# Attention preparation spread over more bodies: token LayerNorm in bodies 1 to 3, token rounding in bodies 4 and 5

### Which function is being tuned?

```python
x = x + tanh(g_xattn) * xattn(layernorm(x), ctx)      # layernorm with eps 1e-5
# inside xattn, for each row b of 8:
ln_out = _ln(hidden, ln_w, ln_b)                      # a second LayerNorm
xq = fp8(bf16(clip(ln_out / in_scale, -448, 448)))    # four scales: q, qx, k, v
q, qx, k, v = (xq * in_scale) @ w.T * w_scale         # 8 groups, 2 query heads each
kx, vx = ctx @ w_kv_x.T                               # ctx: 1601 x 256 per row
out = softmax(q k') v ; xout = softmax(qx kx') vx
x = x + tanh(g_ffn) * ffn(layernorm(x))
```

### Which lines change?

The token LayerNorm of the next row is advanced at steps 4, 6, 10 and 12 of bodies 1, 2 and 3, instead of at every step from 5 on of body 1. The magnitudes of the first half of the tokens are taken at step 8 of body 4 and those of the second half at step 8 of body 5, with GpSimd's part at steps 9 and 11 of the same body; before, both halves were in body 5 (magnitudes at steps 7 and 10, GpSimd at 8, 9, 11 and 12). The context's low halves are computed one 128-row chunk at a time: the first part at steps 10 and 12 of body 5 (before: whole at 13), the second at steps 4 and 7 of body 6 (before: whole at 6), where ScalarE's high halves move from step 4 to step 2. Job XA1 moves from step 3 to step 4 of body 6.

```diff
              7: ["KV1", "SP1"], 8: ["MX1", "KV2"], 9: ["OT", "MX3"], 10: ["NS"], 11: ["KV3"], 12: ["KV4", "MX6", "MX5"],
              13: ["MX2", "MX7"], 14: ["KV5", "NC"]}
 PROJECT_JOBS = ("SP0", "SP1", "KV0", "KV1", "KV2", "KV3", "KV4", "KV5")
-ROUND_JOBS = {1: ["XA0"], 3: ["XA1"]}
+ROUND_JOBS = {1: ["XA0"], 4: ["XA1"]}
 OUTPUT_JOBS = {10: ["PJ0"], 11: ["PJ1"]}
 PREP_JOBS = 25
 ROW_JOBS = G * (PREP_JOBS + 1) + 4
...
         half = b * (ROW_JOBS // 2)
         n = at
         for g in range(1, G):
-            proj, prep, phase_a = not (last and g >= G - 2), not (last and g == G - 1), not last and g == G - 3
-            engine.body(b, g, Jobs(half, n), prep=prep, proj=proj, phase_a=phase_a)
+            proj, prep = not (last and g >= G - 2), not (last and g == G - 1)
+            engine.body(b, g, Jobs(half, n), prep=prep, proj=proj)
             n += len(sum(body_jobs(True, prep, proj, True, proj and g == G - 2, False), []))
         return half, n
 
...
 
         EXP_CREDIT = 2
         PIECE_HI_STEP, PIECE_LO_STEP = 5, 6
-        CTX_STEPS = {G - 3: (0, 9, 13), G - 2: (1, 4, 6)}
+        CTX_STEPS = {G - 3: (0, 9, (10, 12)), G - 2: (1, 2, (4, 7))}
+        TOKEN_BODIES, TOKEN_STEPS = (1, 2, 3), (4, 6, 10, 12)
+        MAG_BODIES, MAG_STEP, ROUND_STEPS = (4, 5), 8, (9, 11)
         SCALE_STEPS = {12: (0, 4), 13: (4, 9), 14: (9, 10)}
         DVE_LO = 8
         POOL_LO = NT - DVE_LO
...
                 self.ap, self.pp = g % 2, 1 - g % 2
                 self.pair = b * (G // 2) + g // 2
                 self.row = b + 1 if g >= G - 2 else b
+                self.more = not (isinstance(b, int) and b == B - 1)
 
             def kv_home(self, j):
 
...
                         nc.scalar.activation(piece_hi[:], piece[:], ACT.Copy).then_inc(piece_hi_done, 1)
                     if proj and k in SCALE_STEPS:
                         self.scale_self(*SCALE_STEPS[k])
-                    if attend and proj and g in CTX_STEPS and k == CTX_STEPS[g][1] and (phase_a or g == G - 2):
+                    if attend and self.more and g in CTX_STEPS and k == CTX_STEPS[g][1]:
                         self.split_ctx(CTX_STEPS[g][0])
 
             def tail(self, b, jobs):
...
         SELF_CHAIN = {8: 7, 9: 5, 10: 2, 11: 99}
         LATE_CHAIN_STEP = 3
         Q_STEPS = 2
-        MAG_STEPS = (7, 10)
         EARLY_STEPS, LATE_STEPS = 1 + (MOMENT_STEPS - RSQRT_STEPS) + 1 + RSQRT_STEPS, 1 + RSQRT_STEPS
         STAT_STEPS = EARLY_STEPS + LATE_STEPS
         class DVE(Body):
...
                 dve, base, n = self.dve, (self.b + 1) * (2 * ST) + 2 * st, [0]
                 if not (isinstance(self.b, int) and self.b < 0 and st == 0):
                     dve.wait_ge(rq_done, (self.b + 1) * ST + st)
-                if not self.early() and st == 0:
+                if not self.early():
                     dve.wait_ge(ro_done, self.at)
 
                 def wait(ins):
...
                 self.magnitudes(yo[:], wait).then_inc(ro_mag, 1)
                 assert n[0] == Q_STEPS
 
-            def split_ctx(self, part):
+            def split_ctx(self, part, c):
                 c0, c1 = CTX_PARTS[part]
-                self.dve.wait_ge(ctx_hi_done, (self.b + 1) * len(CTX_PARTS) + (part + 1))
-                nc.vector.tensor_tensor(ctx_lo[:, :, c0:c1], ctx_in[:, :, 0:c1 - c0], ctx_hi[:, :, c0:c1], ALU.subtract)\
-                    .then_inc(ctx_split, 1)
+                if c == 0:
+                    self.dve.wait_ge(ctx_hi_done, (self.b + 1) * len(CTX_PARTS) + (part + 1))
+                last = nc.vector.tensor_tensor(ctx_lo[:, c, c0:c1], ctx_in[:, c, 0:c1 - c0], ctx_hi[:, c, c0:c1], ALU.subtract)
+                if c == CK - 1:
+                    last.then_inc(ctx_split, 1)
 
             def body(self, b, g, jobs, attend=True, prep=True, proj=True, ot=True, phase_a=False, pj=False):
                 self.index(b, g)
                 self.pj = b - 1
                 first = phase_a and not attend
-                normed = first or (g == 1 and not (isinstance(b, int) and b == B - 1))
-                tokens = self.norm_tokens() if normed else iter(())
+                if first or g == TOKEN_BODIES[0]:
+                    self.tokens = self.norm_tokens() if self.more else iter(())
                 steps = body_jobs(attend, prep, proj, ot, proj and g == G - 2, pj)
                 if first:
-                    for _ in tokens:
+                    for _ in self.tokens:
                         pass
                     for st in range(ST):
                         self.token_magnitudes(st)
                     for part in range(len(CTX_PARTS)):
-                        self.split_ctx(part)
+                        for c in range(CK):
+                            self.split_ctx(part, c)
                 for k, names in enumerate(steps):
                     if k == 0 and attend and ot:
-                        if proj and g == G - 2:
-                            self.dve.wait_ge(rq_done, (b + 1) * ST + ST)
+                        if self.more and g - 1 in MAG_BODIES:
+                            self.dve.wait_ge(rq_done, (b + 1) * ST + (MAG_BODIES.index(g - 1) + 1))
                         self.round_outputs(self.at - 1)
                     if attend and k % 2 == 1:
                         self.low(k + 1)
...
                         for _ in range(SELF_CHAIN.get(k, 0)):
                             if next(self.chain, "done") == "done":
                                 break
-                    if attend and k >= 5:
-                        next(tokens, None)
-                    if attend and phase_a and k in MAG_STEPS:
-                        self.token_magnitudes(MAG_STEPS.index(k))
-                    if attend and proj and g in CTX_STEPS and k == CTX_STEPS[g][2] and (phase_a or g == G - 2):
-                        self.split_ctx(CTX_STEPS[g][0])
+                    if attend and g in TOKEN_BODIES and k in TOKEN_STEPS:
+                        next(self.tokens, None)
+                    if attend and self.more and g in MAG_BODIES and k == MAG_STEP:
+                        self.token_magnitudes(MAG_BODIES.index(g))
+                    if attend and self.more and g in CTX_STEPS and k in CTX_STEPS[g][2]:
+                        self.split_ctx(CTX_STEPS[g][0], CTX_STEPS[g][2].index(k))
                 if attend:
-                    assert next(tokens, None) is None
+                    if g == TOKEN_BODIES[-1]:
+                        assert next(self.tokens, None) is None
                     self.take_outputs(1, g)
                 if first:
                     self.dve.wait_ge(slots_cleared, 16)
...
                 self.job("PJ1", jobs)
 
 
-        ROUND_STEPS = {8: (0,), 9: (1,), 11: (2,), 12: (3,)}
         LATE_NORM_STEP, KEY_STEP = 5, 13
 
         class Pool(Body):
...
                     if attend and k == PIECE_LO_STEP:
                         pool.wait_ge(piece_hi_done, self.at + 1)
                         nc.gpsimd.tensor_tensor(piece_lo[:], piece[:], piece_hi[:], ALU.subtract).then_inc(piece_lo_done, 1)
-                    if attend and phase_a and k in ROUND_STEPS:
-                        for n in ROUND_STEPS[k]:
-                            self.round_tokens(n // 2, n % 2)
+                    if attend and self.more and g in MAG_BODIES and k in ROUND_STEPS:
+                        self.round_tokens(MAG_BODIES.index(g), ROUND_STEPS.index(k))
                     for name in names:
                         jobs.step()
 
```

### Where does the old version spend its time?

The page is one execution under the profiler, slowest core; times in us unless marked ns, Lnnn a source line. Parts: engine busy times, 40 slices in busy tenths (PEclk is TensorE's granted clock), DMA queues, the critical chain, the costliest instruction groups (busy, mean ns, idle before and its releaser), DMA issues. The chain is left out here.

```text
span 3539.1 us, 82210 instructions
## 1 busy us (share of the span) xinstructions
PE 2889.8 (82%) x27075; PEld 2116.4 (60%) x27075; DVE 2882.7 (81%) x7473; ACT 2333.7 (66%) x6380; POOL 1317.4 (37%) x1438
## 2 busy tenths in 40 slices
PE   0778888787878888787878888787879888998687
PEld 0456666565656666565656666565656666666455
DVE  6688987888878987888878987888978988887533
ACT  2567776676757776676757776676757767776232
POOL 4124443344424443344433443344433433444211
PEclk9899999999999999999999999999999999999799
DMA  5000001000000001000000001000000000000612
GB/s 204 31 9 18 18 27 36 10 18 27 20 25 18 18 27 36 9 18 27 20 25 18 18 27 36 10 18 27 21 25 18 18 27 24 17 18 14 193 60 81
DMA packets 83404, 115.51 MB, mean 33 GB/s; under 512 B 7328, under 2 KB 67616, under 8 KB 82208
## 3 DMA queue, kind: packets, MB, share of 16 engines
q1 hardware_dynamic: 81440, 105.86, 9.4%
q0 software_dynamic: 1536, 4.20, 0.4%
HBM read 83.54 MB, written 26.49 MB: 31 GB/s over the span
## 5 line engine op out<-in xcount | busy, mean ns | idle before, releaser
L1154 POOL TENSOR_TENSOR p_lo<-p_f,p_hi 128x512 f16<-128x512 f32 x448 | 540.0, 1205 | 1611.4 <-ACT p_hi L767 1611.2
L658 PE MATMUL o_ps<-v_hi,p_hi 128*128 128x129 f16 (+1 forms) x3840 | 725.4, 226 | 110.2 <-DVE p_lo L997 80.5
L660 PE MATMUL o_ps<-v_hi,p_lo 128*128 128x129 f16 (+1 forms) x3840 | 721.8, 225 | 0.0
L659 PE MATMUL o_ps<-v_lo,p_hi 128*128 128x128 f16 (+1 forms) x3840 | 721.3, 224 | 0.0
L711 ACT ACTIVATE raw_k<-work 128x256 f32<-128x256 f32 (+1 forms) x448 | 164.6, 367 | 678.1 <-PE work L568 677.4
L766 ACT ACTIVATE p_f<-score 128x512 f32<-128x512 f32 (+1 forms) x960 | 576.6, 601 | 25.6 <-PE score L639 18.1
L767 ACT ACTIVATE p_hi<-score 128x512 f16<-128x512 f32 (+1 forms) x960 | 583.1, 607 | 0.0
L568 PE MATMUL work<-wkv_hi,ctx_hi 128*128 128x256 f16 (+1 forms) x1664 | 465.9, 280 | 109.9 <-DVE selfT_lo L906 66.2
L919 DVE TENSOR_REDUCE mx<-work 128x1 f32<-128x834 f32 x512 | 510.0, 1015 | 15.1 <-PE work L588 13.9
L997 DVE TENSOR_TENSOR p_lo<-p_f,p_hi 128x512 f16<-128x512 f32 (+1 forms) x512 | 477.2, 932 | 48.9 <-ACT p_hi L767 37.5
L658 PEld LDWEIGHTS o_ps<-v_hi,p_hi 128*128 128x128 f16 (+1 forms) x3840 | 384.8, 100 | 173.3 <-DVE p_lo L997 91.4
(11 more groups left out here) (260 smaller groups left out, 6788.7 us busy)
## 6 DMA issues: line engine op xcount, KB each, us to landing
smooth<-inv_smooth SPq DMA_DIRECT2D x64, 256.0 KB, 3.4
piece<-in_w_experts SPq DMA_DIRECT2D x64, 216.0 KB, 3.1
w_split<-piece_hi SPq DMA_DIRECT2D x64, 108.0 KB, 2.7
w_split<-piece_lo SPq DMA_DIRECT2D x64, 108.0 KB, 3.0
ctx_in<-in_ctxT SPq DMA_DIRECT2D x8, 833.0 KB, 4.5
w_stage<-in_w_self SPq DMA_DIRECT2D x8, 768.0 KB, 7.1
ctx_in<-in_ctxT SPq DMA_DIRECT2D x8, 768.0 KB, 4.5
ew_hi<-w_split SPq DMA_DIRECT2D x1, 6048.0 KB, 25.1
```

Source lines behind the costliest of these rows:

```text
L658: nc.tensor.matmul(o, ph, v_hi[0:r, ap, k, :], start=first and j in (0, 3), stop=False, skip_group_check=True)
L659: nc.tensor.matmul(o[:, 0:D], ph, v_lo[0:r, ap, k, :], start=False, stop=False, skip_group_check=True)
L660: last = nc.tensor.matmul(o, pl, v_hi[0:r, ap, k, :], start=False, stop=final, skip_group_check=True)
L1154: nc.gpsimd.tensor_tensor(p_lo[0:r, m % RING, :], p_f[0:r, m % RING, :], p_hi[0:r, m % RING, :], ALU.subtract).then_inc(plo_pool, 1)
```

### What were the times without the change?

| what | value |
|---|---|
| measured time, median of 3 runs | 3532.77 us (3529.56 to 3535.08) |
| profiled execution, its own time | 3540.98 us |
| profiled execution, span | 3539.1 us |
| granted TensorE clock, mean | 0.956 |
| TensorE (PE) busy | 2889.8 us, 82% |
| VectorE (DVE) busy | 2882.7 us, 81% |
| ScalarE (ACT) busy | 2333.7 us, 66% |
| GpSimd (POOL) busy | 1317.4 us, 37% |
| DVE, subtraction p_lo (L997), 512 times | 477.2 us, mean 932 ns |
| DVE, context low halves (L1031), 128x1666, 8 times | 22.6 us, mean 2829 ns |
| DVE, scaled tokens rq (L851), 16 times | 19.5 us, mean 1217 ns |

### What was predicted before the run?

VectorE was taken to set the pace where the change acts. Between sums of 4 and about 15 us less per row it took 8, in seven rows 56 us, nothing elsewhere: 3477 us, range 3435 to 3522 us.

### Did it help?

The kernel now needs 0.99% less time.

The changed kernel takes 3498.39 us (median of 3 runs, 3493.42 to 3500.33) against 3532.77 us: 34.4 us less, ratio 0.9901, 95% interval 0.9878 to 0.9923. Timed once more on another occasion beside the kernel before, it took 3492.60 us (4 runs) against 3535.29 us, ratio 0.9876, interval 0.9860 to 0.9893. It is about 1.0 to 1.2% faster.

What follows compares the result with a forecast made beforehand.

Steps and rivals of the forecast that it cites:

- The forecast's 8 us a row: Chosen gain per row where the change acts, 56 us in seven rows, with nothing gained elsewhere.
- The smaller sum: Bodies 1 to 5: each keeps 4.8 us of idle VectorE, about 248.5 us against 252.5, 4 us less per row.
- the LayerNorm's 14.65 us: Token LayerNorm on VectorE: ten portions of about 1.5 us, four to body 1, four to body 2, two to body 3.
- the larger sum: Filled bodies: half the idle time takes up the new portions, TensorE stays at full clock; about 15 us less per row.
- The clock's part: Loaded stretches: TensorE's granted clock falls from 1.00 to 0.92 and 0.90; same matmuls cost about 6 us more in body 1.
- The prediction's condition: In the about 15 us case, TensorE stays at the full clock for want of waits above 3 us.
- the rounding in body 4: One magnitude goes to body 4, which was put at about 46 us against 44.00 for a plain body.
- The context pieces and XA1: The 2.8 us context subtraction becomes two halves; SP0 follows XA1 by one step, which may cost 1 us per row.
- The strongest way to the other side: Portions delay TensorE fully in bodies 2 to 4, clock falls there: 3 us more per row, 3554 us; slower 0.10.

### Why was the prediction right, and where its terms were off?

- **The outcome.** (A body is one of the 64 iterations of the attention, eight to a row; a plain one takes 44.0 us. A portion is one of the ten parts in which the token LayerNorm is worked off.) Forecast were 3477 us, 56 us less, in a range of 3435 to 3522 us; measured were 3498.39 us, 34.4 us less. The direction and the range hold. The forecast's 8 us a row were a choice between a sum of 4 us and one of about 15; they came out as 5.5 us (398.1 to 392.6, by the profiles).
- **The main cause** is the token LayerNorm leaving body 1. With that part alone, and the kernel otherwise as before, the time fell from 3531.01 to 3490.06 us, 41 us; bodies 1 to 3 fell from 148.4 to 141.6 us and the rest of the row did not move. (Seven rows of that are 48 us and not 41, since the profiled executions lay 8.2 us above and 5.1 us below the medians.)
- **Two errors of about 4.5 us a row cancelled, and that is luck.** The smaller sum, with 4.8 us of idle VectorE time kept in each body, had bodies 1 to 3 go from 149.5 to 147 us and bodies 4 and 5 from 103 to 101.5, 4 us less. Measured were 148.4 to 141.4, which is 4.5 us better, and 105.7 to 108.5, which is 4.3 us worse.
- **The first mis-sized term is the LayerNorm's 14.65 us.** VectorE's idle time was forecast well: by the windows of row 1 it stayed 4.9, 4.1 and 4.5 us in bodies 1 to 3 of the changed kernel, so it took up next to nothing, and the larger sum, in which half of it did, is wrong. What shrank is VectorE's busy time. Above the 39.23 us of a plain body the portions took 4.86, 3.22 and 2.32 us, 10.4 in all; 0.9 us of the 14.65 was the bound of the window, the rest is mostly operations that had stood still beside GpSimd's. So a portion has no fixed price: the ten took 8.5 us over two bodies clear of step 8 and 12.2 us over the same two with one of each at step 8.
- **What counts is where the portions stand; whether they fill two bodies or three does not.** The prediction reckoned with idle time that each body has to give. With the ten portions over two bodies and one portion of each at step 8, beside the norm chain (VectorE's row of small dependent operations that normalise the queries and keys), the time was 3521.77 us; with that one at step 14 it was 3487.10 us, beside 3492.60 us over three bodies. TensorE waited 3.3 us for VectorE's low half (the subtraction p_lo, which the product with the values needs) in body 1 with step 8 in use, and 0.7 us without. The kernel before had a portion at every step from 5 on, so also at step 8, and there TensorE waited 3.2 us for the same low half. Its longest wait, 4.5 us, ended right behind a maximum that VectorE started at 629.86 us, after the portion of step 5 (624.64 to 629.74 us, which holds the two-element operation of 2.08 us). In row 1 the stretch with the first of these waits gave 4.1 us of body 1's 11.8, that with the second 4.5 us, and the rest of the body 3.2; bodies 2 and 3 took 4.5 us back. So step 8 alone is not the cause, and how much mere crowding cost, ten portions in one body, was not measured.
- **The clock's part is small but not shown to be nothing.** The prediction counted the fall of TensorE's granted clock as a cost. In body 1 of the changed kernel it made none: 48.7 us at 0.96 and at 1.00, with TensorE busy 41.6 and 40.0 us of them, so that idle time was left to take it up. In body 1 of the kernel before, rows at 0.92 took 60.4 us and rows at 0.94 took 58.9, and in body 5 of the changed kernel rows at 0.89 took 59.2 and rows at 0.94 took 57.6. Which of the two, clock or length, brought the other there is open. The prediction's condition, no waits above 3 us for a full clock, does not hold either: body 1 had 0.96 with no wait above 1.9 us.
- **The second mis-sized term is the rounding in body 4.** It was put at 2 us above a plain body (46), from its three VectorE operations; it measured 6.2 us (50.2). GpSimd's two operations, 2.5 and 2.2 us, and the low halves that queue between and behind them hold up the norm chain: four VectorE operations took 5.6 us, and 1.2 us once GpSimd's rounding worked on 8 columns of 1024, and that kernel took 3466.53 us, body 4 47.0 us. Body 5 was forecast at 3.5 us below its stretch before; it fell by 3.4 us (61.7 to 58.3). So bodies 4 and 5 together lost 2.8 us where 1.5 us of gain were reckoned. The timed totals neither confirm nor exclude this loss: the ratios are 0.9901 and 0.9876 for the change, 0.9873 with both roundings left in body 5.
- **The context pieces and XA1** were allowed a cost of 1 us a row. With them added to the LayerNorm part, the ratio went from 0.9888 to 0.9873, inside the intervals, and the row from 391.1 to 390.6 us: nothing.
- **The strongest way to the other side** was that portions delay TensorE in full in bodies 2 to 4, and that the clock falls there too. The first half came nearly so: for 3.2 and 2.3 us of VectorE work bodies 2 and 3 became 2.5 and 2.0 us longer, and body 4 6.2. The clock stayed at 1.00 in bodies 2 and 3 and fell to 0.93 to 0.97 in body 4. What was missing in that account is body 1, which became 11.5 us shorter.

### What carries over to other kernels?

When two engines are nearly balanced, the step at which side work stands can matter more than over how many iterations it is spread: here one portion a body, moved by six steps, was worth 34.7 us, while two bodies or three made no difference that could be measured. Put side work where no item that the other engine waits for stands behind it, and look at that engine's longest single wait. Price a GpSimd operation not only by its own length but by the VectorE operations that run beside it; a two-element operation that lasts 2 us, ending when GpSimd ends, is the sign. Busy time of VectorE then holds waiting: work that is moved can shrink it, and another operation can take the waiting over.

### What did the runs show of the hardware?

- VectorE operations with both inputs in SBUF stood still until a GpSimd operation ended: one on 128x16 elements (L166) that takes 0.17 us alone took 2.10 us, ending at 780.19, beside GpSimd's, ending at 780.16. Small TENSOR_SCALAR operations, with one input tensor, did so too (x_mean, 128x2, 0.93 us beside GpSimd and 0.17 us else). The maximum over a PSUM tile that ran beside GpSimd's 2.50 us operation took its usual 1.02 us. The Trainium skill, page "SBUF — State Buffer", section "Who interferes with whom", says that a VectorE instruction with two SBUF inputs contends with a GpSimd instruction that reads SBUF, and that of two that contend the first to issue holds the shared ports for its whole instruction while the other fully blocks; the trace agrees, with 2.10 us for 0.17.
- In body 4 of the changed kernel TensorE waited 3.7 us, until 784.59 us; right after it the granted clock stood at 0.50, the lower of the two levels (1.2 of 2.4 GHz), for some 3 us, and then again at the full one. Body 1 took the same 48.7 us in rows with such a fall (mean clock 0.96) and without it (1.00), while body 5 took 59.2 us at 0.89 and 57.6 us at 0.94.
